# A causal mask partly folded into the query-score products of an attention block

### What does this kernel compute?

```python
q = concat([q_c, rope(q_e)], -1); k = concat([k_c, rope(k_e)], -1)
scores = einsum('bhqd,bhkd->bhqk', q, k) * DH ** -0.5
scores = where(tril(ones((T, T))), scores, -inf)
y = einsum('bhqk,bhkd->bhqd', softmax(scores), v)
x = layernorm(x + y.reshape(b, t, c) @ Wc)
x = layernorm(x + mx_quantize(x) @ mx_quantize(weight).T + bias)
```

### What does the change do?

The 53 rows 75 to 127 of both stacks get constants: in q_stack row r holds NEG_BIG for the query positions below r of each block of 128, in k_stack row r holds 1 at key position r and 0 elsewhere, so a product over all 128 rows adds the mask for the key columns 75 to 127 of a diagonal block. The query scores' product is split in two for query blocks 1 to 3: the keys left of the diagonal block over 72 rows, the diagonal block over 128 rows. The mask product covers columns 1 to 74 of each block. Rows 72 to 74 of q_stack are set to zero again with each placement, by three zero rows that the third read of q_rows takes along, since the maxima of an earlier batch stand there. The key scores use 75 rows. max_parts is 128 columns wide (80 of them zeros), so its transpose is 128 by 128. In the start, the stacks are filled by copies of a pattern of 128 columns (VectorE four, ScalarE two, GpSimd two for the first buffer, GpSimd eight for the second) in place of memsets, and SyncE waits for them before the transfers. Left out of the diff below are the declarations of the semaphores.

```diff
@@ -36,6 +36,7 @@
 GROUPS = H // HG
 PARTS = 3
 STACK = PARTS * PARTS * DH
+FILLED = STACK + PARTS
 SLOTS = 11
 WARM = 10
 TILE_BLOCK = (3, 2, 1, 3, 2, 0)
@@ -54,7 +55,6 @@
 HALF = H // 2
 ROW_WRITES = 1 + PARTS
 HALF_READS = PARTS + 1
-TWO_ONES = 1.0 + 0x3F80 / 2 ** 23
 SCALE = float(DH) ** -0.5
@@ -185,8 +185,10 @@
         e_rot = sb("e_rot", [P, T])
         e_rest = sb("e_rest", [P, T])
         neg_max = [sb(f"neg_max{i}", [P, HG, TB]) for i in range(2)]
+        diag_q = sb("diag_q", [P, P], BF16)
+        diag_k = sb("diag_k", [P, P], BF16)
         max_rest = sb("max_rest", [P, HG * TB])
-        max_parts = [sb(f"max_parts{i}", [P, PARTS * HG * TB], BF16) for i in range(2)]
+        max_parts = [sb(f"max_parts{i}", [P, P], BF16) for i in range(2)]
         maxT = [sb(f"maxT{i}", [PARTS * HG * TB, P], BF16) for i in range(2)]
         o_sb = sb("o_sb", [P, T])
         inv_sum = sb("inv_sum", [P, TB, HG, 2])
@@ -232,7 +234,7 @@
         w_downT = probs[1][:, 0:3, :]
 
-        q_rows = nc.dram_tensor("q_rows", (2, PARTS, DH, H * T), BF16).ap()
+        q_rows = nc.dram_tensor("q_rows", (2, PLAIN_ROWS + PARTS, H * T), BF16).ap()
         k_rows = nc.dram_tensor("k_rows", (2, PARTS, PARTS, DH, H * T), BF16).ap()
@@ -248,7 +250,7 @@
         last_attn = [sq_ps[1][:, h, 0:T // 2] for h in range(2)]
         last_xqT = [sk_ps[h][:, 0:T // 2] for h in range(2)]
         last_ffn = [o_ps[:, 0:T // 2], misc[:, 0:T // 2]]
-        mT_ps = misc[0:PARTS * HG * TB, 0:P // 2].bitcast(BF16)
+        mT_ps = misc[:, 0:P // 2].bitcast(BF16)
 
 
         uses = ["projC", "projE", "projR", "v", "yT", "attn", "xqT", "ffn", "mT", "oT"]
...
@@ -335,7 +340,7 @@
             return rows[:, row:row + DE, :].rearrange("i d (h t) -> (d h) i t", t=T)
 
         def q_dst(par, row):
-            return row_view(q_rows[par], row)
+            return row_view(q_rows[par, 0:PLAIN_ROWS, :].rearrange("(i d) c -> i d c", i=PARTS), row)
 
         def k_dst(par, row, i):
             return row_view(k_rows[par][:, i], row)
@@ -380,13 +385,14 @@
             def place_heads(par, h0, h1, placed):
 
-                q_src = q_rows[par].rearrange("i d c -> (i d) c")[:, h0 * T:h1 * T]
+                q_src = q_rows[par][:, h0 * T:h1 * T]
                 k_src = k_rows[par].rearrange("j i d c -> (j i d) c")[:, h0 * T:h1 * T]
                 sp.dma_start(k_stack[par][0:STACK, h0:h1, :].rearrange("p h t -> p (h t)"), k_src) \
                   .then_inc(placed, 16)
                 for j in range(PARTS):
                     r = j * PLAIN_ROWS
-                    sp.dma_start(q_stack[par][r:r + PLAIN_ROWS, h0:h1, :].rearrange("p h t -> p (h t)"), q_src) \
+                    count = PLAIN_ROWS + (PARTS if j == PARTS - 1 else 0)
+                    sp.dma_start(q_stack[par][r:r + count, h0:h1, :].rearrange("p h t -> p (h t)"), q_src[0:count]) \
                       .then_inc(placed, 16)
 
             def place_half(b, par, half):
@@ -440,15 +446,23 @@
                         sp.sem_inc(out_free, 1)
 
             sp.sem_inc(out_free, 1)
-            sp.wait_ge(consts_set, 1)
-            sp.wait_ge(ones_set, 1)
+            sp.wait_ge(no_max_set, 1)
+            for i in range(2):
+                sp.dma_start(q_rows[i, PLAIN_ROWS:, :].rearrange("r (a b c) -> (r a) b c", b=2, c=P),
+                             max_parts[i][0:96, :].unsqueeze(1).to_broadcast([96, 2, P])) \
+                  .then_inc(zero_rows_written, 16)
             write_plain(0, 0)
+            sp.wait_ge(zero_rows_written, 16 * 2)
+            settle(sp, settled)
+            sp.wait_ge(diag_rows_set[0], 8)
+            settle(sp, settled)
             sp.wait_ge(c_written, 16 * ROW_WRITES)
             sp.wait_ge(e_written, 16 * ROW_WRITES)
             place_heads(0, 0, HG, quarter_placed)
             place_heads(0, HG, HALF, half_placed[0])
             place_heads(0, HALF, H, half_placed[1])
             write_plain(1, 1)
+            sp.wait_ge(diag_rows_set[1], 8)
             all_steps(sp, step)
             for h in range(2):
                 sp.wait_ge(last["out_ready"], h + 1)
@@ -572,11 +586,15 @@
                     heads = list(range(h0, h0 + HG))
                 width = (qb + 1) * P
                 for i, h in enumerate(heads):
-                    pe.matmul(bank[:, i * width:(i + 1) * width], q[0:STACK, h, qb * P:(qb + 1) * P],
-                              k[0:STACK, h, 0:width], start=(i == 0), stop=False, skip_group_check=True)
+                    c0, c1 = i * width, (i + 1) * width
+                    if qb > 0:
+                        pe.matmul(bank[:, c0:c1 - P], q[0:STACK, h, qb * P:(qb + 1) * P],
+                                  k[0:STACK, h, 0:qb * P], start=(i == 0), stop=False, skip_group_check=True)
+                    pe.matmul(bank[:, c1 - P:c1], q[:, h, qb * P:(qb + 1) * P], k[:, h, qb * P:width],
+                              start=(i == 0 and qb == 0), stop=False, skip_group_check=True)
                 nh = len(heads)
-                diag = bank[:, 0:nh * width].rearrange("p (h k) -> p h k", h=nh)[:, :, qb * P:width]
-                mm = pe.matmul(diag, ident_bf[:], neg_mask[:, 0:nh, :], start=False, stop=True,
+                diag = bank[:, 0:nh * width].rearrange("p (h k) -> p h k", h=nh)[:, :, qb * P + 1:qb * P + FILLED]
+                mm = pe.matmul(diag, ident_bf[:], neg_mask[:, 0:nh, 1:FILLED], start=False, stop=True,
                                skip_group_check=True)
                 if s % 2 == 1 or s == 10:
                     mm.then_inc(sq_ready, 1)
@@ -597,8 +615,8 @@
                 else:
                     pieces = [(h0 + u // 2, 1, 0), (h0 + u // 2, 3, 3 * P)]
                 for h, kb, col in pieces:
-                    mm = pe.matmul(ps_t[:, col:col + T - kb * P], k[:, h, kb * P:(kb + 1) * P],
-                                   q[:, h, kb * P:T], start=True, stop=True, skip_group_check=True)
+                    mm = pe.matmul(ps_t[:, col:col + T - kb * P], k[0:FILLED, h, kb * P:(kb + 1) * P],
+                                   q[0:FILLED, h, kb * P:T], start=True, stop=True, skip_group_check=True)
                 mm.then_inc(sk_ready, 1)
@@ -692,6 +710,11 @@
                     ins = nc.scalar.activation(dst[:, :, e, :, e * VO:e * VO + DH], src[:, :, e, :, :], ACT.Copy)
                 ins.then_inc(bank_taken["v"], 1)
 
+            act.wait_ge(diag_rows_made, 2)
+            for h in range(0, HALF, HG):
+                nc.scalar.activation(q_stack[0][64:128, h:h + HG, :].rearrange("p h (b c) -> p (h b) c", c=P),
+                                     diag_q[64:128, :].unsqueeze(1).to_broadcast([64, HG * TB, P]), ACT.Copy) \
+                  .then_inc(diag_rows_set[0], 1)
             act.wait_ge(w_fused, 1)
             nc.scalar.activation(w_cer[:, :, :].rearrange("p k c -> p (k c)"), misc[:, 0:3 * C], ACT.Copy) \
               .then_inc(w_fused_sb, 1)
@@ -736,7 +759,7 @@
                         if (g, s - 1, "mT") in misc_uses(b) and is_group(n + 1):
                             act.wait_ge(bank_ready["mT"], n + 2)
                             reached(act, max_rows_placed, 16 * n)
-                            nc.scalar.activation(maxT[(g + 1) % 2][:, :], mT_ps, ACT.Copy) \
+                            nc.scalar.activation(maxT[(g + 1) % 2][:, :], mT_ps[0:PARTS * HG * TB, :], ACT.Copy) \
                               .then_inc(bank_taken["mT"], 1)
                         if g == 1 and s < TB and is_batch(b - 2):
@@ -826,7 +849,15 @@
                 ins.then_inc(ln_mean_var[i], 1)
 
 
-            nc.vector.memset(k_stack[0][64:128, :, :].bitcast(F32), TWO_ONES).then_inc(ones_set, 1)
+            def place_diag(dst, src, h):
+
+                return nc.vector.tensor_copy(
+                    dst[64:128, h:h + HG, :].rearrange("p h (b c) -> p (h b) c", c=P),
+                    src[64:128, :].unsqueeze(1).to_broadcast([64, HG * TB, P]))
+
+            dve.wait_ge(diag_rows_made, 2)
+            for h in range(0, H, HG):
+                place_diag(k_stack[0], diag_k, h).then_inc(diag_rows_set[0], 1)
 
             def first_parts(i):
@@ -1132,29 +1163,44 @@
                 pool.affine_select(out=t[:], in_=t[:], compare_op=ALU.not_equal, fill=1.0, base=0,
                                    pattern=[[-1, P]], channel_multiplier=1).then_inc(zeros_set, 1)
 
-            pool.memset(neg_mask[:], 0.0).then_inc(zeros_set, 1)
-            pool.wait_ge(zeros_set, 3)
+            for t in (neg_mask, diag_q, diag_k):
+                pool.memset(t[:], 0.0).then_inc(zeros_set, 1)
+            pool.wait_ge(zeros_set, 5)
+            pool.affine_select(out=diag_q[:], in_=diag_q[:], compare_op=ALU.is_ge, fill=NEG_BIG, base=0,
+                               pattern=[[1, P]], channel_multiplier=-1).then_inc(zeros_set, 1)
+            pool.affine_select(out=diag_k[:], in_=diag_k[:], compare_op=ALU.not_equal, fill=1.0, base=0,
```

(38 more changed lines are left out.)

### Where does the old version spend its time?

One profiled execution on the slowest core, in us unless ns is written; L12 is line 12 of the kernel. 1 busy time (PEld: TensorE's weight loads), 2 busy tenths in 40 slices (PEclk: granted clock), 3 DMA queues, 4 the chain that ended last, 5 costly groups with the idle time before them and its releaser, 6 DMA issues.

```text
span 411.1 us, 8103 instructions
## 1 busy us (share of the span) xinstructions
PE 362.3 (88%) x2829; PEld 189.3 (46%) x2869; DVE 315.7 (77%) x541; ACT 250.5 (61%) x497; POOL 209.9 (51%) x394
## 2 busy tenths in 40 slices
PE   8815997999999999999999999999999999987642
PEld 5412443455544554455455544554455444542422
DVE  3665774667799878978897889788978798859485
ACT  1220174766786678667867786677777676768400
POOL 9700133534385648564856467645855435445313
PEclk9865598999999999999999999999999999999956
DMA  8278347513751365336532654267405710001000
GB/s 237 57 174 192 105 93 182 117 53 87 177 126 54 79 169 125 85 78 148 118 85 83 168 118 104 54 158 149 108 28 138 171 31 27 3 4 53 2 26 26
DMA packets 31704, 40.99 MB, mean 100 GB/s; under 512 B 4128, under 2 KB 28064, under 8 KB 29504
## 3 DMA queue, kind: packets, MB, share of 16 engines
q1 hardware_dynamic: 30832, 39.69, 40.2%
q10 hardware_dynamic: 832, 0.79, 0.8%
HBM read 25.40 MB, written 14.68 MB: 97 GB/s over the span
## 4 chain that ended last, share of the span: by engine, by line
PE 50%; DVE 29%; DMA 6%; issue 6%; ACT 5%; POOL 2%; ACTq 1%; SPq 0%; POOLq 0%; DVEq 0%
DVE neg_max L897 13%; PE o_ps L625 12%; PE sq_ps L575 12%; PE sk_ps L600 9%; PE sq_ps L579 4%; PE misc L517 4%; DMA q_stack<-maxT 3%; PE misc L549 2%; ACT x L758 2%; DMA k_rows<-e_parts 2%; ACT probs L795 1%; DVE r_even L1001 1%; PE misc L540 1%; DMA q_stack<-q_rows 1%; DVE amax L959 1%
## 5 line engine op out<-in xcount | busy, mean ns | idle before, releaser
L897 DVE TENSOR_REDUCE neg_max<-sq_ps 128x2 f32<-128x1024 f32 (+2 forms) x192 | 195.2, 1038 | 57.8 <-PE sq_ps L579 56.6
L795 ACT ACTIVATE probs<-sk_ps 128x512 f32<-128x512 f32 x320 | 183.2, 595 | 66.2 <-PE sk_ps L600 62.1
L575 PE MATMUL sq_ps<-k_stack,q_stack 72*128 72x512 bf16 (+3 forms) x512 | 119.1, 313 | 10.5 <-DVE neg_max L897 6.1
L600 PE MATMUL sk_ps<-q_stack,k_stack 128*128 128x128 bf16 (+3 forms) x494 | 109.4, 299 | 9.2 <-ACT probs L795 5.5
L1210 POOL TENSOR_SCALAR_AFFINE_SELECT probs<-probs 128x512 f32<-128x512 f32 x64 | 45.3, 708 | 111.3 <-ACT probs L795 111.3
L625 PE MATMUL o_ps<-probs,v_aug 128*32 128x512 f32 (+3 forms) x1024 | 89.3, 445 | 1.3 <-POOL probs L1210 0.2
L575 PEld LDWEIGHTS sq_ps<-k_stack,q_stack 72*128 72x128 bf16 x512 | 46.9, 100 | 74.0 <-issue 29.4
L579 PE MATMUL sq_ps<-neg_mask,ident_bf 128*128 128x128 bf16 (+2 forms) x330 | 80.2, 243 | 0.0
L600 PEld LDWEIGHTS sk_ps<-q_stack,k_stack 128*128 128x128 bf16 x512 | 42.4, 97 | 49.6 <-ACT probs L795 18.8
L579 PEld LDWEIGHTS sq_ps<-neg_mask,ident_bf 128*128 128x128 bf16 x352 | 35.6, 101 | 5.6 <-issue 0.3
L625 PEld LDWEIGHTS o_ps<-probs,v_aug 128*32 128x32 f32 x1024 | 22.4, 108 | 26.3 <-issue 20.5
(11 more groups left out here) (158 smaller groups left out, 404.5 us busy)
## 6 DMA issues: line engine op xcount, KB each, us to landing
k_stack<-k_rows SPq DMA_DIRECT2D x15, 576.0 KB
q_stack<-q_rows SPq DMA_DIRECT2D x45, 192.0 KB
k_rows<-c_parts SPq DMA_DIRECT2D x24, 192.0 KB, 3.3
k_rows<-e_parts SPq DMA_DIRECT2D x21, 192.0 KB, 3.2
xT<-in_xT_dram SPq DMA_DIRECT2D x8, 256.0 KB, 2.7
x_res<-in_x_dram SPq DMA_DIRECT2D x8, 256.0 KB, 3.0
out_dram<-out_sb SPq DMA_DIRECT2D x7, 256.0 KB, 3.7
probs<-in_downT_dram SPq DMA_DIRECT2D x3, 512.0 KB, 5.9
```

What stands on the lines that cost most here:

```text
L575: pe.matmul(bank[:, i * width:(i + 1) * width], q[0:STACK, h, qb * P:(qb + 1) * P], k[0:STACK, h, 0:width], start=(i == 0), stop=False, sk ...
L600: mm = pe.matmul(ps_t[:, col:col + T - kb * P], k[:, h, kb * P:(kb + 1) * P], q[:, h, kb * P:T], start=True, stop=True, skip_group_check=True)
L795: nc.scalar.activation(probs[g % 2][:, s // 2, half:half + T], sk_ps[s % 2][:], ACT.Exp, scale=SCALE).then_inc(exp_ready, 1)
L897: nc.vector.tensor_reduce(dst, src, AX.X, ALU.max, negate=True).then_inc(sq_taken, 1)
```

### How fast was the old version?

| what | value |
|---|---|
| time, median of 3 runs | 411.3 us (411.11 to 415.7) |
| profiled execution, its own time | 412.58 us |
| its span | 411.1 us |
| granted TensorE clock, mean of the core | 0.936 |
| TensorE products busy | 362.3 us (88%), 2829 instructions |
| TensorE weight loads busy | 189.3 us (46%), 2869 instructions |
| VectorE busy | 315.7 us (77%) |
| ScalarE busy | 250.5 us (61%) |
| GpSimd busy | 209.9 us (51%) |
| chain that ended last | PE 50%, DVE 29%, DMA 6%, issue 6%, ACT 5%, POOL 2% |
| query-score products (L575) | 119.1 us, 512 products, mean 313 ns |
| mask products (L579) | 80.2 us, mean 243 ns |
| maxima (L897) | 195.2 us, 192 reductions, mean 1038 ns |
| exponentials (L795) | 183.2 us, 320, mean 595 ns |

### What was expected?

TensorE was taken as the tightest engine, 97% busy from 86 to 286 us, with VectorE close behind. From 411.3 us, less 3.5 for half of TensorE's relief, plus 0.5 for the start: 408.3 us, range 401.5 to 413.5.

### Faster or slower?

Slower: a run takes 2.1% more time than it did.

The changed kernel took 421.66 us (median of 4 runs, 420.91 to 421.82), the kernel before 413.24 us in the runs beside it (411.11 to 415.7). The ratio of their runs is 1.021, 95% interval 1.0162 to 1.0258: slower by about 8.4 us, clear of noise, though the interval leaves open whether by more than 2%. Ratios here leave out executions over 1.5% above the quickest of the same kernel; medians and ranges hold all. The profiled execution took 421.68 us, its span is 420.0 us against 411.1.

A forecast was written before the change was run, and what follows sets the result against it.

The forecast's parts named there:

- The price of the mask products: TensorE's masks: cutting 54 of 128 columns saves 0.024 us a block, 12 us in all; 6 us if weight loads set a floor.
- the forecast's 4 to 10 us: TensorE's relief from narrower masks, less the cost of the added products; middle 7 us.
- The 384 more products: Query scores on TensorE: 12 more products a group without more columns, some 5 ns each, cost 2 us.
- half of TensorE's relief passes through: Where TensorE and VectorE wait for each other: VectorE's unchanged maxima are close behind, so 3.5 us of 7 is gained.
- 2.5 us for each of GpSimd's copies: In the start: a copy of 2,048 elements takes 2.5 us, all ten 25 us, mostly fitting before the first scores.
- the feared late work on the maxima: GpSimd after the start: copies at half the estimated pace move its first maxima work from 42.6 to beyond 55 us.
- the 0.5 us allowed for this part: In the start: GpSimd's copies replacing memsets mostly fit its free time, adding 0.5 us to the kernel.
- The forecast's strongest way to a longer time: In the start: GpSimd's copies at half the estimated pace delay its maxima work; about 421 us. Slower by over 2%: 0.09.

The follow-up runs named there:

- fillers: Two unused products of 512 columns more in each of 20 slots of the last two groups; changed kernel 419.11 us, kernel before 417.92 us.

### Why was the prediction wrong?

The forecast was 408.3 us, faster by 3 us (411.3, less 3.5 for the masks, plus 0.5 for the start), and at most 413.5; measured were 421.66 us, 2.1% slower. The main cause of the measured outcome is the way in which the second buffer's constants are filled in the start: eight copies on GpSimd beside VectorE's chains. With nothing changed but the place of these copies (four on ScalarE, four on GpSimd at a later time) the kernel took 414.08 us, the same as the kernel before within the interval (ratio 0.9967, 0.9927 to 1.0007). In the traces 4.25 us of this are the earlier start, shown step by step; most of the rest is a shorter last stage, and how the copies bear on that stage is open.

**The price of the mask products was right.** The forecast gave a mask of 74 columns 0.024 us less than one of 128, if columns set the pace, and 0.06 us as a floor if the next weight load did. Columns set it: the mask holds TensorE for 0.03 us in place of 0.06, with a weight load of 128 columns behind it. So the relief of TensorE was at the upper end of the forecast's 4 to 10 us or above it (an estimate: 0.38 us a group, 12 us). The Trainium skill, TensorE: Matmul & The Clock Gate, section Back-to-back issue gap, states a sustained spacing of about 81 ns for products of 128 columns with their weight loads, and a floor of about 25 ns for isolated products of up to 64 columns; this trace shows 60 ns and 30 ns for 128 and 74 columns, so the measurement decides for the lower ones.

**The 384 more products were priced a little too high, as far as the traces show.** The forecast gave them, by which each query-score product is split in two, 5 ns each, 2 us. The two products of a head take 0.23 us from start to start, as the single one did, and with split products, masks of full width and the copies moved the groups are 10.02 to 11.14 us apart against 10.02 to 11.20 in the kernel before. That kernel took 1.1% longer than the kernel before all the same (ratio 1.0107, 1.0042 to 1.0172), and what made it so is open.

**That half of TensorE's relief passes through was too much.** This was the step that made 3.5 us of the 7 by which the forecast relieved TensorE. Between the first score and the last transpose of maxima the change gained 0.8 us (335.4 against 336.2 us). A batch in which nothing waits gains 0.59 us (42.17 us, with the copies moved, in place of 42.76), 4 us over seven batches. But in the changed kernel's own trace the four batches in the middle took 171.2 us against 171.0. Of the four groups of a batch one gains nothing, 10.02 us in both, and the last gives the others' gain back (11.10 to 12.10 us in place of 11.20): it waits for the transfer of the maxima, which the chain charged with 3% of the span before and 8% after. In the changed kernel's timeline of transfers and products:

```profile
236.93 0.80 SPq L431 DMA_DIRECT2D q_stack<-maxT  x1
...
242.90 0.39 PE L618 MATMUL sk_ps<-q_stack,k_stack 75*128 75x512 bf16 x1 [0.91 <-DMA q_stack<-maxT]
```

The key scores start 5.97 us after the issue and wait 0.91 us for the landing. In the kernel before the same product came 5.33 us after the issue (234.00 to 239.33 us), released by ScalarE, so the transfer was hidden there. It had been issued 5.06 us behind the large read ahead of it (228.94 us); in the changed kernel only 4.03 us behind (232.90 to 236.93 us). The next group's transpose then came 11.82 us after its forerunner in place of 11.20. Holding back the reads behind this transfer, in the kernel with the copies moved, did not shorten it (the kernel took 419.44 us against 414.08, and the chain still held 5.4 to 7.2 us for it). That the wait can be removed by issuing it ahead of the earlier reads was not tried.

**The start was priced as GpSimd's own time only.** The forecast took 2.5 us for each of GpSimd's copies and found room for them on that engine. The copies did take 2.2 us each (8.78 us for four) and ended at 31.8 us, ahead of the first maxima, so the feared late work on the maxima did not come. The failed step is the 0.5 us allowed for this part: they ran beside VectorE and its steps with two SBUF operands took up to 2.37 us in place of 0.69. So the weight that VectorE quantises behind them, and whose transpose TensorE takes ahead of the scores, came 6.36 us late (37.20 us in place of 30.84), and the first scores started 3.65 us late. A delay of that kind is paid about one for one: a memset of 3.1 us in the same chain of the kernel before started its scores 3.7 us late and cost 3.8 us. The Trainium skill, SBUF — State Buffer, section Who interferes with whom, says that a step of VectorE with both inputs in SBUF contends with GpSimd's reads over a shared port pair, which one of the two holds for its whole instruction. The trace agrees: the steps with an operand in PSUM stayed at 0.69 us, and the slowest ones, 2.37 us, last about as long as one copy.

**The clock of the last stage was not in the sum at all.** This is the second failed step: the forecast had no term for it. In the profiled executions it is the larger part, 6.0 of the 8.9 us by which the span grew. With the last query scores done, TensorE had gaps, and its clock fell to half (1.2 GHz) for 20 us in the changed kernel. Products put into these gaps held it at full speed: the kernel took 419.11 us in place of 421.66, while the same products cost the kernel before 3.7 us (417.92 against 414.19). The traces fit: this stage took 40.7 to 41.1 us where the clock held, 41.4 to 41.7 us where it was low for about 7 us in the first half of the stage, 46.5 and 46.7 us where it was low for about 20. So in the traced executions the clock made this stage long. How much it makes in the others is open: the four executions of the changed kernel had mean granted clocks of 0.901 (the traced one), 0.928, 0.928 and 0.915, and all took 420.9 to 421.8 us. What decides whether it falls is not settled. A gap alone did not do it: the kernel before had one as well (1.10 us of work from 368 to 370 us) and kept its clock. The delay alone did not do it (the kernel before, made 3.7 us late, kept its full clock to 390 us), and the narrow masks are not needed for it (with full masks and split products it fell too). All five traces of kernels with split products and without fillers show a fall that begins between 370 and 380 us and lasts 7 to 21 us, the two of kernels with whole products show none ahead of 385 us, so that the split itself brings it about is not ruled out; these are single traces of each, and the times of one kernel spread over 5 to 12 us in ten runs.

**The forecast's strongest way to a longer time** was that GpSimd's copies run at half the estimated pace and make its first work on the maxima late. It named about the right time, 421 us, by luck: the copies kept their pace.

### What carries over to other kernels?

Before work is moved to GpSimd, look not only for room on GpSimd but for what VectorE does at that time: here a copy between SBUF tiles made two-operand SBUF steps beside it up to 3.4 times as long (2.37 us in place of 0.69), on the chain that starts the pipeline. A cheap step saved on the busiest engine is worth only what the next limits leave of it, here a small transfer behind large reads. And where an engine's work ends in gaps, look at the granted clock of that stage before and after: here the stage took 46.7 us with the clock at half for 20 us and 40.7 us with the full one, twice what the change was to save.

### What did the runs show that was not expected?

- Holding GpSimd's eight copies back until the first batch's parts were made moved the damage and did not mend it: beside them a VectorE step over 4 elements, which has one tile as its input, took 1.55 us (0.17 us before) and one over 128 elements with two inputs 1.71 us (0.29 us before), and the first scores started at 40.63 us.
- With the copies moved, ScalarE filled 64 partitions by 2,048 elements in 1.83 us a copy (7.30 us for four) beside the quantising of the weight, and VectorE's steps kept their 0.17 to 0.29 us.
- A transfer of 12 KB issued 2 to 4 us behind some 1.2 MB of reads of the same queue took 5.9 us to land, whether or not more reads followed it; that it waited for those ahead was not tested.
